# One reciprocal square root for k and q together

## What was changed

The sums of squares of k and q of a tile go into one buffer `ssq` (index 0 for q, 1 for k). One `qk_clip` on VectorE and one `qk_inverse` on GpSimd, each on 16 columns and after both sums, take the place of `k_clip` and `q_clip`, `k_inverse` and `q_inverse` on 8 columns each. Every step's position is new; among others the `exp_table` step, both `tanh` steps and the `keep_busy_late` steps stand at other places. Below, of `ORDER` only the lines spoken of are kept.

```diff
--- before.py
+++ after.py
@@ -48,92 +48,90 @@
 ORDER = {
...
-        "keep_busy_late": [588, 589, 592, 595],
-        "exp_table": [423],
-        "tanh": [468, 507],
-        "k_rope": [57, 93, 126, 228, 304, 357, 399, 462],
-        "k_clip": [54, 139, 157, 223, 277, 352, 398, 461],
-        "q_clip": [71, 118, 156, 176, 282, 344, 418, 449],
-        "inverse_std": [16, 22, 80, 91, 209, 263, 314, 375, 446, 517, 533, 568],
-        "k_sum": [63, 135, 190, 240, 318, 368, 407, 477],
-        "k_inverse": [56, 144, 180, 230, 279, 356, 400, 463],
-        "q_inverse": [96, 127, 161, 211, 288, 346, 421, 452],
-        "q_sum": [69, 117, 167, 218, 295, 341, 429, 458],
...
+        "keep_busy_late": [513, 515, 521, 551],
+        "exp_table": [2],
+        "tanh": [151, 212],
+        "k_rope": [48, 86, 128, 186, 291, 323, 383, 446],
+        "inverse_std": [18, 24, 70, 105, 210, 255, 313, 367, 447, 505, 529, 548],
+        "k_sum": [56, 144, 176, 194, 302, 331, 389, 465],
+        "q_sum": [61, 121, 159, 230, 277, 354, 398, 436],
+        "qk_clip": [77, 127, 145, 208, 280, 338, 406, 445],
+        "qk_inverse": [79, 130, 164, 214, 284, 341, 408, 449],
...
 }
@@ -195,7 +193,7 @@
         w1_sb = sb("w1_sb", [P, LAYERS, 2 * HID])
         b1_sb = sb("b1_sb", [HC, LAYERS, 2 * NHC])
         w2_sb = sb("w2_sb", [HC, LAYERS, NHC, D])
-        minus_half = sb("minus_half", [P, HEADS])
+        minus_half = sb("minus_half", [P, 2 * HEADS])
         stats = sb("stats", [P, NT + TILES, 6])
@@ -222,12 +220,9 @@
         hT_lo = sb("hT_lo", [P, SEQS, SEQ + 1], F32R)
         k_sq = sb("k_sq", [P, 2, HEADS, DH])
         q_sq = sb("q_sq", [P, 2, HEADS, DH])
-        k_ssq = sb("k_ssq", [P, 2, HEADS, 2])
-        q_ssq = sb("q_ssq", [P, 2, HEADS, 2])
-        k_ssq_c = sb("k_ssq_c", [P, 2, HEADS])
-        q_ssq_c = sb("q_ssq_c", [P, 2, HEADS])
-        k_rnorm = sb("k_rnorm", [P, NT, HEADS])
-        q_rnorm = sb("q_rnorm", [P, NT, HEADS])
+        ssq = sb("ssq", [P, 2, 2, HEADS, 2])
+        ssq_c = sb("ssq_c", [P, 2, 2 * HEADS])
+        rnorm = sb("rnorm", [P, NT, 2, HEADS])
         qa = sb("qa", [P, 2, INNER])
         qb = sb("qb", [P, 2, INNER])
         ka = sb("ka", [P, 2, INNER])
@@ -319,10 +314,8 @@
         q_squared = sem("q_squared")
         k_ssq_summed = sem("k_ssq_summed")
         q_ssq_summed = sem("q_ssq_summed")
-        k_ssq_ready = sem("k_ssq_ready")
-        q_ssq_ready = sem("q_ssq_ready")
-        k_rnorm_ready = sem("k_rnorm_ready")
-        q_rnorm_ready = sem("q_rnorm_ready")
+        ssq_ready = sem("ssq_ready")
+        rnorm_ready = sem("rnorm_ready")
         qab_ready = sem("qab_ready")
         q_summed = sem("q_summed")
         kab_ready = sem("kab_ready")
@@ -449,17 +442,11 @@
                 pool.tensor_tensor(wqkv_lo[:, i], wqkv_sb[:, 1, i], wqkv_hi[:, i],
                                    ALU.subtract).then_inc(w_split, 1)
-            def k_inverse(n):
-
-                pool.wait_ge(k_ssq_ready, n + 1)
-                pool.tensor_tensor(k_rnorm[:, n % NT, :], k_ssq_c[:, n % 2], minus_half[:],
-                                   ALU.pow).then_inc(k_rnorm_ready, 1)
-
-            def q_inverse(n):
-
-                pool.wait_ge(q_ssq_ready, n + 1)
-                pool.tensor_tensor(q_rnorm[:, n % NT, :], q_ssq_c[:, n % 2], minus_half[:],
-                                   ALU.pow).then_inc(q_rnorm_ready, 1)
+            def qk_inverse(n):
+
+                pool.wait_ge(ssq_ready, n + 1)
+                pool.tensor_tensor(rnorm[:, n % NT].rearrange("p i h -> p (i h)"), ssq_c[:, n % 2], minus_half[:],
+                                   ALU.pow).then_inc(rnorm_ready, 1)
             def q_sum(n):
@@ -469,9 +456,9 @@
             def q_norm(n):
                 pool.wait_ge(q_summed, n + 1)
-                pool.wait_ge(q_rnorm_ready, n + 1)
+                pool.wait_ge(rnorm_ready, n + 1)
                 pool.tensor_tensor(heads(qa[:, n % 2]), heads(qa[:, n % 2]),
-                                   q_rnorm[:, n % NT, :].unsqueeze(2).broadcast_to([P, HEADS, DH]),
+                                   rnorm[:, n % NT, 0, :].unsqueeze(2).broadcast_to([P, HEADS, DH]),
                                    ALU.mult).then_inc(qrot_ready, 1)
             def k_sum(n):
...
@@ -679,8 +665,7 @@
             dve.memset(hT_hi[HALF:P, :, 0:1].bitcast(F32), 0.0)
             dve.memset(hT_lo[HALF:P, :, 0:1].bitcast(F32), 0.0)
             dve.memset(act_set[:], 0.0)
-            dve.memset(k_ssq[:, :, :, 1:2], 1e-24)
-            dve.memset(q_ssq[:, :, :, 1:2], 1e-24)
+            dve.memset(ssq[:, :, :, :, 1:2], 1e-24)
             dve.memset(minus_half[:], -0.5).then_inc(filled, 1)
             dve.memset(v_sb[:, :, :, DH:VH], 1.0).then_inc(ones_made, 1)
@@ -736,29 +721,24 @@
                 dve.wait_ge(k_squared, n + 1)
                 if n >= 2:
-                    dve.wait_ge(k_ssq_ready, n - 1)
-                dve.tensor_reduce(k_ssq[:, n % 2, :, 0], k_sq[:, n % 2], AXX, ALU.add).then_inc(k_ssq_summed, 1)
-
-            def k_clip(n):
+                    dve.wait_ge(ssq_ready, n - 1)
+                dve.tensor_reduce(ssq[:, n % 2, 1, :, 0], k_sq[:, n % 2], AXX, ALU.add).then_inc(k_ssq_summed, 1)
+
+            def qk_clip(n):
                 dve.wait_ge(k_ssq_summed, n + 1)
-                if n >= 2:
-                    dve.wait_ge(k_rnorm_ready, n - 1)
-
-                dve.tensor_reduce(k_ssq_c[:, n % 2], k_ssq[:, n % 2], AXX, ALU.max).then_inc(k_ssq_ready, 1)
+                dve.wait_ge(q_ssq_summed, n + 1)
+                if n >= 2:
+                    dve.wait_ge(rnorm_ready, n - 1)
+
+                dve.tensor_reduce(ssq_c[:, n % 2], ssq[:, n % 2].rearrange("p i h c -> p (i h) c"), AXX,
+                                  ALU.max).then_inc(ssq_ready, 1)
             def q_sums(n):
                 dve.wait_ge(q_squared, n + 1)
                 if n >= 2:
-                    dve.wait_ge(q_ssq_ready, n - 1)
-                dve.tensor_reduce(q_ssq[:, n % 2, :, 0], q_sq[:, n % 2], AXX, ALU.add).then_inc(q_ssq_summed, 1)
-
-            def q_clip(n):
-                dve.wait_ge(q_ssq_summed, n + 1)
-                if n >= 2:
-                    dve.wait_ge(q_rnorm_ready, n - 1)
-
-                dve.tensor_reduce(q_ssq_c[:, n % 2], q_ssq[:, n % 2], AXX, ALU.max).then_inc(q_ssq_ready, 1)
+                    dve.wait_ge(ssq_ready, n - 1)
+                dve.tensor_reduce(ssq[:, n % 2, 0, :, 0], q_sq[:, n % 2], AXX, ALU.add).then_inc(q_ssq_summed, 1)
             def q_rope(n):
@@ -896,7 +876,7 @@
             for step, item in in_order({
                     "tables": tables, "in_stats": in_stats, "in_aggregate": in_aggregate, "in_norm": in_norm, "hT_rest": lambda i: hT_rest(WHOLE + i),
-                    "q_sums": q_sums, "k_sums": k_sums, "q_clip": q_clip, "k_clip": k_clip,
+                    "q_sums": q_sums, "k_sums": k_sums, "qk_clip": qk_clip,
                     "q_rope": q_rope, "k_rope": k_rope,
                     "max_even": lambda n: maxima(n, 0),
                     "max_odd": lambda n: maxima(n, 1), "inverse_sums": inverse_sums, "norm_values": norm_values,
```

More of the change, by code:

```diff
@@ L50 @@
 ORDER = {
[L51 to L73, removed]
-        "keep_busy_late": [588, 589, 592, 595],
-        "exp_table": [423],
-        "round_weights": [171, 243, 253],
@@ L77 @@
[L77 to L92, removed]
-        "tanh": [468, 507],
-        "o_copy": [187, 237, 291, 355, 426, 480, 505, 550],
-        "norm_copy": [217, 276, 327, 388, 467, 529, 546, 578],
-        "gelu": [235, 241, 246, 285, 294, 298, 347, 349, 358, 402, 405, 413, 494, 497, 509, 541, 544, 552, 555, 561,
@@ L97 @@
[L97 to L102, removed]
-        "k_rope": [57, 93, 126, 228, 304, 357, 399, 462],
-        "k_sums": [45, 114, 147, 181, 273, 342, 394, 456],
-        "k_clip": [54, 139, 157, 223, 277, 352, 398, 461],
-        "q_sums": [67, 110, 151, 172, 278, 340, 411, 445],
-        "dec_bias": [84, 162],
@@ L108 @@
-        "q_clip": [71, 118, 156, 176, 282, 344, 418, 449],
[L109 to L122, removed]
-        "inverse_std": [16, 22, 80, 91, 209, 263, 314, 375, 446, 517, 533, 568],
-        "split_weights": [201, 247, 268],
-        "k_sum": [63, 135, 190, 240, 318, 368, 407, 477],
-        "k_inverse": [56, 144, 180, 230, 279, 356, 400, 463],
@@ L135 @@
-        "in_aggregate": [13, 18, 75, 81],
-        "ffn_aggregate": [206, 261, 312, 373, 443, 516, 530, 564],
+        "keep_busy": [1, 3, 4, 5, 6, 7, 8, 9, 10, 11, 13, 14, 17, 20, 21, 22, 23, 26, 27, 28, 31, 33, 34, 35, 38, 39,
+        42, 43, 44, 49, 50, 52, 53, 57, 58, 63, 71, 72, 75, 83, 87, 94, 95, 102, 103, 104, 109, 110, 118, 120],
+        "x_transpose": [29, 41, 84, 117, 247, 303, 363, 413],
+        "k_project": [36, 59, 97, 156, 256, 314, 371, 419],
+        "q_project": [45, 76, 125, 177, 258, 316, 377, 421],
@@ new lines @@
+        "dec_tokens": [64, 143],
+        "dec_query": [62, 136],
```

(82 more changed lines are left out.)

## The program it belongs to

```python
def l2norm(t):
    return t / jnp.clip(jnp.linalg.norm(t, axis=-1, keepdims=True), 1e-12)

def _layer(x, wqkv, qs, ksc, wo, lg, lb, w1, b1, w2, b2):
    h = shift_token(x)
    q, k, v = jnp.split(h @ wqkv, 3, axis=-1)          # 8 heads of 64
    q = l2norm(q) * qs
    k = l2norm(k) * ksc
    q, k = rotary_xpos(q, k)
    o = local_attention(q, k, v)                       # softmax over a window
    x = x + o @ wo
    h = layernorm(shift_token(x)) * lg + lb
    a, g = jnp.split(h @ w1 + b1, 2, axis=-1)
    return x + (a * gelu(g)) @ w2 + b2

xn = _layernorm(x)
s = tanh(concat([xn, causal_attention(xn)]) @ w_out.T + b_out)
g = silu(two_layers(xn))
out = x + s * g
```

## Where the time went without the edit

| | |
|---|---|
| time, median of 3 runs | 119.48 us (119.25 to 119.98) |
| profiled execution, slowest core | span 117.0 us (all cores 116.6 to 117.0) |
| PE busy | 107.7 us (92%) |
| ACT busy | 87.5 us (75%) |
| DVE busy | 79.7 us (68%) |
| POOL busy | 78.5 us (67%), in 87 instructions |
| POOL busy from 9.4 to 28.0 us | 18.12 of 18.60 us |
| POOL busy from 28.0 to 46.7 us | 18.05 of 18.70 us |
| POOL busy from 74.0 to 99.0 us | 15.72 of 25.00 us |
| chain that ended last, by engine | PE 42%, POOL 29%, ACT 10%, DVE 9%, issue 7% |
| granted TensorE clock from 9.4 to 99.0 us | 1.00 of full speed |

### One profiled run, no edit

How to read it: one execution, slowest core, us unless ns; L and a number is a source line. 1 busy time by engine, 2 the same in 40 slices (tenths; PEclk the granted TensorE clock), 3 DMA queues, 4 the chain that set the end, 5 groups by cost and what they waited for, 6 DMA issues and landing times.

```text
span 117.0 us, 3182 instructions; the slowest of 8 cores (116.6 to 117.0 us)
## 1 busy us (share of the span) xinstructions
PE 107.7 (92%) x1122; PEld 85.8 (73%) x1122; DVE 79.7 (68%) x221; ACT 87.5 (75%) x217; POOL 78.5 (67%) x87
## 2 busy tenths in 40 slices
PE   5999999999997999999899999989699999989780
PEld 4665756767896878789788888769488977878650
DVE  1439896992966855599739955895992184555762
ACT  4044699499796799929997999899849979982440
POOL 0507999999999998789848993995999102501200
PEclk9999999999999999999999999999999999999998
DMA  3799995310000001200000004000000021000010
GB/s 70 170 282 305 306 284 177 109 34 0 8 0 0 6 0 42 49 6 3 0 0 6 0 3 91 8 0 0 0 6 0 0 59 38 0 22 6 3 45 22
DMA packets 3887, 6.32 MB, mean 54 GB/s; under 512 B 558, under 2 KB 1966, under 8 KB 3872
## 3 DMA queue, kind: packets, MB, share of 16 engines
q1 hardware_dynamic: 3872, 6.12, 18.9%
HBM read 4.79 MB, written 0.26 MB: 43 GB/s over the span
## 4 chain that ended last, share of the span: by engine, by line
PE 42%; POOL 29%; ACT 10%; DVE 9%; issue 7%; DVEq 0%; ACTq 0%; POOLq 0%
PE psum L1136 6%; POOL k_rnorm L455 6%; POOL q_rnorm L461 6%; PE psum L915 4%; POOL qa L467 4%; POOL ka L486 4%; POOL ka L480 3%; PE psum L1067 3%; ACT prob L584 3%; PE psum L950 3%; POOL qa L473 3%; PE psum L1084 3%; PE psum L1046 2%; PE psum L1075 2%; POOL wqkv_lo L449 2%
## 5 line engine op out<-in xcount | busy, mean ns | idle before, releaser
L584 ACT ACTIVATE prob<-psum,nmax 128x128 f32<-128x128 f32 x64 | 17.5, 387 | 1.7 <-DVE nmax L787 1.5
L455 POOL TENSOR_TENSOR k_rnorm<-k_ssq_c,minus_half 128x8 f32<-128x8 f32 x8 | 13.1, 1643 | 6.7 <-DVE k_ssq_c L748 6.7
L1136 PE MATMUL psum<-hnT,w_sb 128*114 128x128 f32 (+1 forms) x96 | 13.8, 280 | 0.7 <-ACT hnT L608 0.7
L461 POOL TENSOR_TENSOR q_rnorm<-q_ssq_c,minus_half 128x8 f32<-128x8 f32 x8 | 13.2, 1645 | 0.1
L1136 PEld LDWEIGHTS psum<-hnT,w_sb 128*114 128x114 f32 (+1 forms) x96 | 11.5, 178 | 2.0 <-ACT hnT L608 1.2
L945 PE MATMUL psum<-wqkv_sb,hT 128*128 128x512 f32 x24 | 12.4, 609 | 0.0
L440 POOL TENSOR_SCALAR var_eps<-mean_var 128x1 f32<-128x1 f32 x12 | 2.7, 222 | 14.4 <-DVE mean_var L699 14.4
L620 ACT ACTIVATE gl<-psum,b_sb 114x128 f32<-114x128 f32 (+1 forms) x24 | 8.5, 367 | 4.5 <-PE psum L1136 4.2
L467 POOL TENSOR_TENSOR qa<-qa,qb 128x512 f32<-128x512 f32 x8 | 10.2, 1270 | 1.9 <-DVE qb L771 1.9
L787 DVE TENSOR_REDUCE nmax<-psum 128x4 f32<-128x512 f32 x16 | 10.4, 681 | 1.0 <-PE psum L1037 1.0
L836 DVE SCALAR_TENSOR_TENSOR hidT<-psum,b_sb,gl 114x128 f32<-114x128 f32 (+1 forms) x24 | 7.9, 345 | 3.8 <-ACT gl L620 3.5
(11 more groups left out here) (130 smaller groups left out, 303.2 us busy)
## 6 DMA issues: line engine op xcount, KB each, us to landing
wqkv_sb<-in_wqkv SPq DMA_DIRECT2D x6, 256.0 KB, 9.5
v_mid<-v_sb SPq DMA_DIRECT2D x8, 130.0 KB, 2.3
w_sb<-in_w SPq DMA_DIRECT2D x1, 682.0 KB
wo_sb<-in_wo SPq DMA_DIRECT2D x1, 512.0 KB, 10.2
late_sb<-in_late SPq DMA_DIRECT2D x1, 450.5 KB, 9.1
decode_sb<-in_decode SPq DMA_DIRECT2D x1, 448.0 KB, 7.2
rotate_sb<-in_rotate SPq DMA_DIRECT2D x2, 192.0 KB, 5.2
w_sb<-in_w SPq DMA_DIRECT2D x1, 342.0 KB
```

Source lines behind the costliest of these rows:

```text
L455: pool.tensor_tensor(k_rnorm[:, n % NT, :], k_ssq_c[:, n % 2], minus_half[:], ALU.pow).then_inc(k_rnorm_ready, 1)
L461: pool.tensor_tensor(q_rnorm[:, n % NT, :], q_ssq_c[:, n % 2], minus_half[:], ALU.pow).then_inc(q_rnorm_ready, 1)
L584: ins = act.activation(prob[:, n % 2, e, j * P:(j + 1) * P], S[e][:, j * P:(j + 1) * P], ACT.Exp, bias=nmax[:, n % 2, e, j:j + 1])
L1136: ins = pe.matmul(bank[0:H, cols], w1_sb[:, l, f], hnT[:, n % 2], start=True, stop=True)
```

## Measured

Run time went up by 7.8%.

| | before | after |
|---|---|---|
| time, median | 119.37 us (119.24 to 119.98, 4 runs) | 129.38 us (127.95 to 131.87, 4 runs) |
| ratio to before | | 1.0777, 95% interval 1.0702 to 1.0852 |
| span of the profiled execution, slowest core | 117.0 us | 127.8 us |
| POOL busy, instructions | 78.5 us, 87 | 76.0 us, 79 |
| DVE busy, instructions | 79.7 us, 221 | 80.7 us, 212 |

The account below looks back on a forecast made before the run. GpSimd was taken to set the pace in layer 0, with TensorE mostly behind it. Four cheaper powers (1.6 us) less a later start (0.4 us) gave 119.5 - 1.2 = 118.3 us, range 117.1 to 119.6 us.

Parts of the forecast that it names:

- One power over 16 columns takes about 2.9 us, 0.40 us less than the pair.: GpSimd, layer 0: 0.156 us a column above 0.40 us fixed; four pairs in the chain give 1.6 us less.
- The start moves by 0.4 us.: GpSimd's first work on q and k waits for VectorE's rotation, ending near 9.8 us: 0.4 us later than 9.43.
- Behind the start, GpSimd goes on almost without a break, so four cheaper powers bring the end of layer 0 forward, by 1.2 us net.: GpSimd, layer 0, 9.43 to 46.65 us: busy 36.2 of 37.3 us, so 1.6 - 0.4 = 1.2 us off its end.
- the joint wait: Each tile's wait for both sums: it may keep some of the 1.2 us gain; no size given.
- Behind layer 0 the chain is mostly TensorE's, which can at most keep the gain.: Layer 1: a cheaper power is worth little there; TensorE, already well filled, may keep some of the 1.2 us.
- The rest of the order carries the gain on.: Behind layer 0: no rule seen that takes all of the 1.2 us gain; the other new positions given no size.
- the way to the slower side: ScalarE's Exp load falls before layer 1's first softmax, 1.3 us; TensorE takes half the gain: 120.2 us; slower by over 1%: 0.10.

Follow-up runs that it names:

- run 376: Not a run label but a verb and a count: from 46 to 80 us TensorE ran 326 matmuls where, in the kernel before, it had run 376.

## Review

### Why the prediction was wrong

The forecast was 118.3 us (117.1 to 119.6), faster by over 1% with a chance of 0.48 and slower with 0.10; the kernel took 129.38 us. The main cause is not the merged power, which is a gain of 1.0 us, but where the steps stand. Each engine runs its steps in one fixed order, so a step that comes late holds up all behind it, and through them the other engines. The joint place that the merge forces on the two powers costs 6.5 us: with the powers side by side in the old order and nothing merged, the kernel took 125.71 us against 119.23. The new positions of everything else cost another 4.7 us: the merged kernel took 124.69 us in the old order and 129.38 in the new one. With the merge undone and the new order kept it took 129.84 us.

- *One power over 16 columns takes about 2.9 us, 0.40 us less than the pair.* Right: 2.91 us, 0.38 us less than 3.29. It is worth 1.0 us at equal places in the old order (125.71 against 124.69 us); in the new one the difference (129.84 against 129.38) is within the scatter.
- *The start moves by 0.4 us.* Too small: GpSimd's first work on q and k moved from 9.43 to 10.97 us on the slowest cores, by 1.5 us, since k's rotation also had to wait for q's rotation tables, whose data landed there at 9.20 us; on core 4, where VectorE got that data at 8.08 us, it moved by 1.0 us, from 8.82 to 9.85.
- *Behind the start, GpSimd goes on almost without a break, so four cheaper powers bring the end of layer 0 forward, by 1.2 us net.* This is the step that failed. On the slowest cores layer 0's last norm ended 4.4 us later, at 51.04 in place of 46.65 us: of the stretch from its first work on q and k, GpSimd was busy 36.01 of 40.07 us, where it had been busy 36.2 of 37.3. The idle time grew by 3 us, and the busy time hardly fell, as a layer norm's power and one more addition now stand ahead of that norm. The stream had been gapless because the pairs of powers stood apart: k's first power ran in time that was idle anyway, and in the next three tiles q's norm went ahead of k's power. A joint power needs both sums, and it stands in front of both norms. With that place alone changed, q's norms in the second to fourth tile started 2.9, 3.7 and 4.2 us later. The prediction named the joint wait and gave it no price; by the run with it alone it is 6.5 us in the old order, of which about 1 us is a lower granted clock on some cores.
- *Behind layer 0 the chain is mostly TensorE's, which can at most keep the gain.* This left the loss in layer 1 at nothing, and there it more than doubled. At the same clock the changed kernel was 3.4 us behind at the end of layer 0's attention and 9.5 us behind one tile later, and from 46 to 80 us TensorE ran 326 matmuls where it had run 376: it can also be starved. With the joint place alone it was 3.0 us behind at the first tile and 5.8 us at the end; with the seventh tile's powers apart again it was 4.7 us.
- *The rest of the order carries the gain on.* Taken for granted and wrong. With the powers side by side in both, the new order took 4.1 us more than the old. One piece is known: the Exp table, whose load ahead of layer 1 was given up, 1.0 us, as the way to the slower side had it. For the first tiles one more is seen, not tried by a run: layer 1's rotation tables, 1.97 us on VectorE ahead of the second tile's clip, for which GpSimd waited 1.52 us. Setting the powers apart again in the new order brought nothing (130.36 us), and moving one third of an MLP, whose gelu stood in front of the second layer-1 tile's key copy, took back what the Exp step gives. The remainder is many small crossings, or ones not found; that stays open.
- *TensorE's clock* wasn't in the sum. On some cores its granted clock fell. In the one run at a full clock on all cores the time was 127.95 us, so this is about 1.4 of the 10.0 us; what brought it on stays open, as three of eight cores fell behind a gap of 0.9 us between matmuls, and five kept 1.00 through the same gap.
- *The range.* It covered errors in one sum, 1 us either way, while nearly all of some 600 positions on four engines had changed. The diff shows that; a forecast that leaves out what can't be priced needs a wide slower side.

### What to carry to other kernels

When a merged instruction needs two inputs, price the place and not only the duration: look in the timeline at what the two separate ones filled, here an idle start and time behind the first norm. In a statically ordered kernel a new order is a change of its own; run the merge in the old order and the old instructions in the new order before judging either. Put a table load that will be needed ahead of a wait, as the 1x1 Exp did. And compare cores at the same granted clock before giving a difference of 1 us to a step.

### What the runs showed of the hardware

- A power on GpSimd over 1, 8 and 16 columns took 0.57, 1.64 and 2.91 us: nearly a straight line, of about 0.16 us a column above 0.4 us.
- A table load of 1.28 us started only once the waits of the activation behind it had ended (1.45 us idle, then the load at 84.24 us), so it added to the wait in place of filling it; in front of a 1x1 Exp without that wait it filled it (the load at 82.27 us, the softmax at 83.72).
- TensorE's granted clock fell on some cores in a kernel that is busy throughout, and a gap alone doesn't say on which. On the slowest core TensorE idled 0.91 us; 1 us later a matmul of 512 columns took 0.77 us where the same form had just taken 0.47 us, and from 73.5 to 79.9 us the granted clock was 0.73. Two other cores fell to 0.73 and 0.74 in that stretch, and five kept 1.00 with the same gap of 0.90 to 0.91 us. The slowest core, then core 5, which kept its clock:

```profile
73.68 0.47 PE L930 MATMUL psum<-wqkv_hi,hT_hi 128*128 128x512 f32 x1 [0.91 <-ACT hT_hi L522]
...
74.76 0.77 PE L930 MATMUL psum<-wqkv_hi,hT_hi 128*128 128x512 f32 x1
```

```profile
73.98 0.47 PE L930 MATMUL psum<-wqkv_hi,hT_hi 128*128 128x512 f32 x1 [0.91 <-ACT hT_hi L522]
...
75.06 0.47 PE L930 MATMUL psum<-wqkv_hi,hT_hi 128*128 128x512 f32 x1
```

The page of the profile shows TensorE 87% busy over the span. The Trainium skill (Perfetto Trace Analysis, Identifying the Most-Contended Engine) says that TensorE's matmul busy share is no good measure of how near it is to its peak; this case agrees: over 34 us at the same clock it was 31.07 us busy with 326 matmuls and 32.76 us with 376.
